# VectorE's statistics one by one among the row maxima, the moments' chain and GpSimd's power later

**Trace summary.** One profiled execution on the slowest core, in us unless ns is written; L12 is line 12 of the kernel. 1 busy time (PEld: TensorE's weight loads), 2 busy tenths in 40 slices (PEclk: granted clock), 3 DMA queues, 4 the chain that ended last, 5 costly groups with the idle time before them and its releaser, 6 DMA issues. The chain is left out here.

```text
span 1185.0 us, 35958 instructions
## 1 busy us (share of the span) xinstructions
PE 1038.8 (88%) x14846; PEld 501.6 (42%) x14846; DVE 885.4 (75%) x2426; ACT 725.5 (61%) x949; POOL 317.9 (27%) x467
## 2 busy tenths in 40 slices
PE   4558587897999999999999999999999999998393
PEld 2337233332444543544444444444354443265173
DVE  5426446777999999999999999999999992066153
ACT  4435354333776767767777777777776778824261
POOL 2730765221111210212211212111021121125645
PEclk9869899997999999999999999999999999999697
DMA  9464376235230320331130132031033000034462
GB/s 341 148 207 152 94 239 201 100 134 145 74 152 5 87 60 7 87 80 24 50 99 8 32 90 69 7 101 48 4 84 80 24 16 9 6 114 139 175 204 75
DMA packets 88783, 111.78 MB, mean 94 GB/s; under 512 B 30895, under 2 KB 72901, under 8 KB 88334
## 3 DMA queue, kind: packets, MB, share of 16 engines
q1 hardware_dynamic: 80256, 91.26, 25.7%
q0 software_dynamic: 6144, 16.28, 4.1%
q10 hardware_dynamic: 2220, 1.96, 0.6%
HBM read 58.56 MB, written 47.33 MB: 89 GB/s over the span
## 5 line engine op out<-in xcount | busy, mean ns | idle before, releaser
L1112 ACT ACTIVATE at_e<-at_s 128x1024 f32<-128x1024 f32 (+3 forms) x640 | 538.0, 895 | 207.7 <-PE at_s L1266 207.5
L590 DVE TENSOR_REDUCE pm<-at_b 128x1 f32<-128x512 f32 x714 | 468.9, 685 | 28.7 <-PE at_b L579 26.6
L579 PE MATMUL at_b<-k,q 96*32 96x512 bf16 (+3 forms) x4704 | 383.8, 353 | 14.4 <-DVE pm L591 5.0
L1266 PE MATMUL at_s<-q,k 99*32 99x512 bf16 (+3 forms) x5120 | 352.6, 349 | 4.7 <-ACT at_e L1112 3.4
L1239 PE MATMUL at_o<-at_e,v 128*32 128x512 f32 (+3 forms) x2560 | 299.6, 530 | 0.0
L1087 POOL TENSOR_SCALAR_AFFINE_SELECT at_e<-at_e 128x256 f32<-128x256 f32 x256 | 102.5, 406 | 595.8 <-ACT at_e L1112 592.8
L579 PEld LDWEIGHTS at_b<-k,q 96*32 96x32 bf16 x4704 | 132.3, 95 | 254.9 <-DVE pm L590 116.4
L591 DVE CUSTOM_DVE_ANT_0 at_junk<-at_b,maskneg 128x128 bf16<-128x128 f32 (+1 forms) x462 | 220.5, 485 | 17.3 <-issue 13.1
L1266 PEld LDWEIGHTS at_s<-q,k 99*32 99x32 bf16 x5120 | 139.6, 97 | 120.8 <-ACT at_e L1112 39.1
L1239 PEld LDWEIGHTS at_o<-at_e,v 128*32 128x32 f32 x2560 | 81.9, 111 | 42.9 <-ACT osb L1103 4.3
L691 POOL TENSOR_TENSOR AT<-pr_rest,AT 128x1024 bf16<-128x1024 f32 x16 | 34.2, 2136 | 66.6 <-ACT AT L742 66.6
(11 more groups left out here) (168 smaller groups left out, 892.6 us busy)
## 6 DMA issues: line engine op xcount, KB each, us to landing
slots<-empty SPq DMA_DIRECT2D x16, 520.0 KB, 7.7
f_xe<-slots SPq DMA_DIRECT2D x14, 520.0 KB, 8.4
q_parts<-AT SPq DMA_DIRECT2D x8, 768.0 KB, 3.6
q<-q_parts SPq DMA_DIRECT2D x32, 192.0 KB, 3.2
k_parts<-AT SPq DMA_DIRECT2D x8, 768.0 KB, 3.6
k<-k_parts SPq DMA_DIRECT2D x32, 192.0 KB, 3.4
f_we<-w_t SPq DMA_DIRECT2D x2, 2048.0 KB, 14.9
slot_rows<-f_ye SPq DMA_DIRECT2D x16, 256.0 KB, 2.1
```

What stands on the lines that cost most here:

```text
L579: last = pe.matmul(bank[q:q + cols, 0:width], m.Q[s][0:ROWS, w, h, t % BT * P + q:t % BT * P + q + cols], m.K[s][0:ROWS, c, h, 0:width], s ...
L590: return nc.vector.tensor_reduce(out, bank[:, 0:width], AX.X, ALU.max)
L1112: nc.scalar.activation(ex[n % ERING][:, 2 * half:2 * half + 2, off:WIN], score[half][:, :, off:WIN], ACT.Exp).then_inc(exp_done, 1)
L1266: last = pe.matmul(score[half][k:k + COLS, h, off:WIN], K[s][:, kb // BT, hh, key:key + COLS], Q[s][:, w, hh, off:WIN], start=True, stop=True)
```

**Timings so far.**

| what | us |
|---|---|
| time, median of 3 (1186.51 to 1188.15) | 1186.52 |
| the profiled execution's own time | 1186.89 |
| its span in the trace | 1185.0 |
| PE (TensorE) busy | 1038.8 (88%) |
| DVE (VectorE) busy | 885.4 (75%) |
| ACT (ScalarE) busy | 725.5 (61%) |
| POOL (GpSimd) busy | 317.9 (27%) |

**Reference program.**

```python
x = x + 0.5 * ffn(layernorm(x))       # 8 experts, top-1, 512 slots each
x = x + attention(layernorm(x))       # causal, 2 x 2048 tokens, 16 heads of 16
x = x + 0.5 * ffn(layernorm(x))

def layernorm(x, eps=1e-5):
    return (x - mean(x)) / sqrt(var(x) + eps)

def attention(x):
    q, k, v = x @ Wq.T, *split(x @ Wkv.T)
    sim = mask(q * dh ** -0.5 @ k.T)
    e = exp(sim - max(sim))
    return (e @ v / (sum(e) + 1e-8)) @ Wo.T
```

**Change tried.** In a block j that has a block j + 2, VectorE's four statistics operations stand one each behind the first maxima instead of together behind them; the chain of seven small operations (`combine`) that makes mean and variance of them stands behind the split of q and two more maxima instead of ahead of that split; the shift stands near the end of the block's maxima instead of right behind the split of k. GpSimd's power, which needs the chain, stands between the third parts of q and k instead of ahead of both.

```diff
--- before.py
+++ after.py
@@ -669,27 +669,34 @@
                 mo.shift(dve, j)
             for j in range(BLOCKS):
                 a, b, c = after[j]
+                follows = j + 2 < BLOCKS
+                if follows:
+                    dve.wait_ge(x_in[j + 2], 16 * BT)
+                for t in range(BT):
+                    maxima(j, min(t + 1, a - 1))
+                    if follows:
+                        mo.stats_of((j + 2) * BT + t)
                 maxima(j, a - 1)
-                if j + 2 < BLOCKS:
-                    moments(j + 2)
                 split(j, 0)
-                maxima(j, min(a + 2, a + b - 1))
+                maxima(j, a + 1 if a else 0)
+                if follows:
+                    mo.combine(dve, j + 2)
                 maxima(j, a + b - 1)
                 split(j, 1)
-                if j + 2 < BLOCKS:
+                maxima(j, a + b + c - 3)
+                if follows:
                     mo.shift(dve, j + 2)
                 maxima(j, a + b + c + (LAST_CHUNKS if j == BLOCKS - 1 else 0))
 
         @block.gpsimd
         def _(pool):
-            def third_parts(j):
+            def third_part(j, n):
                 s = j % 2
-                if j >= 2:
+                if j >= 2 and n == 0:
                     pool.wait_ge(stored[s], j // 2 * (dmas * 16))
-                for n in range(2):
-                    pool.wait_ge(part2[n], j + 1)
-                    nc.gpsimd.tensor_tensor(parts[:, s, n, 2, :], rest[:, s, n, :], parts[:, s, n, 1, :], ALU.subtract)\
-                        .then_inc(part3[n], 1)
+                pool.wait_ge(part2[n], j + 1)
+                nc.gpsimd.tensor_tensor(parts[:, s, n, 2, :], rest[:, s, n, :], parts[:, s, n, 1, :], ALU.subtract)\
+                    .then_inc(part3[n], 1)
 
             def gather(j):
 
@@ -709,9 +716,10 @@
             gather(3)
 
             for j in range(BLOCKS):
+                third_part(j, 0)
                 if j + 2 < BLOCKS:
                     mo.gpsimd(pool, j + 2)
-                third_parts(j)
+                third_part(j, 1)
                 if j + 4 < BLOCKS:
                     gather(j + 4)
 
```

**After the run.** The edit hardly moved the run time (+0.26%).

| what | before, us | after, us |
|---|---|---|
| time, median of 18 runs each | 1186.62 (1184.87 to 1190.68) | 1189.86 (1187.13 to 1193.06) |
| the profiled execution's own time | 1186.89 | 1190.29 |
| its span in the trace | 1185.0 | 1188.4 |
| PE busy | 1038.8 | 1042.0 |
| DVE busy | 885.4 | 888.1 |

The ratio is 1.0026 with a 95% interval of 1.0017 to 1.0036: the change makes the kernel slower by a quarter of a per cent.

What follows compares the result with a forecast made beforehand. TensorE sets the projection's pace, standing where VectorE's row maxima come late. Shorter first waits, new second waits and block 2's gain summed to about -0.2 us: 1186.3 us, 8 times in 10 between 1182.3 and 1189.0.

Steps and rivals of the forecast that it cites:

- up to 1.8 us of TensorE's wait behind the block of statistics, chain and split could go: Projection: TensorE's wait after VectorE's statistics, moments and split could shrink by 1.8 us in blocks 4 and 5, about 1.1 in block 3.
- the moved chain would meet GpSimd's third part and be held by it, with a second wait of 2 to 2.6 us: Blocks 3 to 5: chain held beside GpSimd's third part, about 2 us more on VectorE, second TensorE wait 2 to 2.6 us.
- block 2 would gain 0.4 to 1.5 us by the shift that is no longer held: Block 2: the later shift escapes GpSimd's hold, but the chain stands before the first maxima; 0.4 to 1.5 us gained.
- blocks 3 and 4 would lose 0.5 to 0.9 us each and block 5 nothing, the sum with block 2 about -0.2 us and the time 1186.3: Net over blocks 2 to 5: first waits cut, second waits added; sum about -0.2 us; chance of within 0.2% 0.55.
- without the hold the time would be 1182.3 us: Rival: chain not held by GpSimd, 1.8 + 1.8 + 1.0 us back less about 0.5; faster by over 0.2%, chance 0.27.

**Why the prediction was wrong: the mechanism was right, the fall of the clock was left out of its sum.**

The main cause of the slower time: **the change moved VectorE's chain of moments behind the split of q and let GpSimd start its third part without waiting for that chain, so the two meet, and GpSimd holds the chain for about 2 us in each of three blocks.** Shown by putting back either half alone, in one series with the kernel before (1186.50 us) and the change (1189.04). With GpSimd's order put back, the power ahead of the third parts and VectorE's list untouched, the kernel took 1177.78 us; with the chain put back ahead of the split of q and GpSimd's order untouched, 1178.93. The rest of the change is thus worth about 8.7 us; the overlap costs 11.3.

- *That up to 1.8 us of TensorE's wait behind the block of statistics, chain and split could go.* Right: in block 4 the wait of 2.72 us became 0.98.
- *That the moved chain would meet GpSimd's third part and be held by it, with a second wait of 2 to 2.6 us.* Right: the held operations ended within 0.04 us of the third part's end in blocks 3, 4 and 5, and the second waits were 1.71, 2.59 and 2.04 us. The Trainium skill says in "SBUF — State Buffer", section "Who interferes with whom", that a VectorE instruction with two inputs in SBUF contends with a GpSimd instruction that reads SBUF. In its section "Summary: rules for kernel authors" it says that the second of the two to issue is blocked until the first finishes. Block 5 agrees: a SCALAR_TENSOR_TENSOR that began 0.21 us behind the third part (229.48 against 229.27) took 1.98 us and ended with it. In blocks 3 and 4 the rows do not show that order: by their starts a TENSOR_TENSOR (2.31 us) and a SCALAR_TENSOR_TENSOR (2.40 us) had begun 0.13 and 0.22 us ahead of the third part that held them (188.20 against 188.33, 206.04 against 206.26).
- *That block 2 would gain 0.4 to 1.5 us by the shift that is no longer held.* Somewhat more, 2.14 us, but only 0.44 of it in TensorE's waits (1.97 before, 1.01 + 0.52 after). The other 1.70 goes with the fall of the clock behind the held shift (0.91 in that block before, 1.00 after), for which the forecast had no term.
- *That blocks 3 and 4 would lose 0.5 to 0.9 us each and block 5 nothing, the sum with block 2 about -0.2 us and the time 1186.3.* Here the prediction failed: its sum added up waits alone and put the clock behind the new waits at nothing. Measured from one start of ScalarE's copy of the values to the next, block 3 lost 0.91 us and block 5 0.53, but block 4 lost 3.81. Its waits alone are 0.85 us longer (0.98 + 2.59 against 2.72), as forecast; the other 2.96 us go with TensorE's clock, which behind the second wait was at its lower level (0.85 in that block's mean, 1.00 before): a product of eight matmuls took 1.92 us in place of 1.04, the transposes 1.97 in place of 1.09, and five steps in a row 2.87 us more than before. A second trace of the same kernel had the same fall, 22.75 us for the block; without the hold the block took 17.84 us at a clock of 1.00. The time came to 1189.86 us.
- The sum was also taken low. Its own terms, 1.0 to 1.8 us lost in blocks 3 and 4 and 0.4 to 1.5 gained in block 2, give -0.5 to +1.4, with +0.45 in the middle and not -0.2.
- *That without the hold the time would be 1182.3 us.* Its terms add up to 4.1 us less, or 1182.4. Right in direction and too small: with GpSimd's order put back the kernel took 1177.78. In its trace TensorE's waits in blocks 2 to 5 are 4.39 us less than in the kernel before (5.12 against 9.51), close to the forecast, and the four blocks are 7.23 us shorter (67.94 against 75.17). The rest of that goes with the clock: the falls in blocks 2 and 5, which the kernel before had, are gone. The remaining 1.5 us of the measured 8.7 lie outside these blocks and were not traced.

Waits and clock together make up the 3.11 us by which the four blocks are longer: TensorE's waits for maxima add up to 9.51 us before (1.97, 1.99, 2.72, 2.83) and 10.86 after (1.01 + 0.52, 1.00 + 1.71, 0.98 + 2.59, 0.80 + 0.21 + 2.04), 1.35 more, which is the upper end of the forecast's own terms; the other 1.8 are put down to the clock, 1.70 less in block 2 and 2.96 more in block 4. That block 2 gave back so much was luck for the forecast, which had counted on no clock there either.

**What to carry to other kernels.**

Before moving a small VectorE operation to a place where VectorE seems free, look at what GpSimd does in that stretch, not only at whether the operands are ready: four elements a row waited 2.3 us for a GpSimd operation that they had no data in common with. Where the overlap can't be avoided by place, order by a dependence: GpSimd's power, set ahead of its long operation, made GpSimd wait for the chain, and GpSimd, busy for 27% of the span, had the time to spare: with this order the kernel took 1177.78 us, the fastest of all that were run. And when a change makes a new wait of TensorE, price the clock behind it as well, as a term that may or may not come: in block 4 it cost 2.96 us, where the waits had grown by 0.85, and in block 3, behind a wait of 1.71 us, nothing.

**What the runs showed of the hardware that was not expected.**

- A held VectorE operation shows as busy, not as idle: in the changed kernel VectorE's busy time of block 4 rises from 13.74 to 16.05 us with nearly the same work (39 and 40 instructions). A mean duration far above its neighbours (427 ns for the third operation of the chain, where the two like it ahead of it take 159 and 165) is what gives it away, and then an end that falls together with the end of a GpSimd operation.
- Not every VectorE operation is held. The statistics, with one input in SBUF, took their usual 0.42 us in the middle of a third part (222.91 us, third part 221.79 to 223.94), maxima from PSUM 0.69, and the split with one input in PSUM 1.23 (171.26 us with the chain behind the split of k, third part 170.75 to 172.90).
- In block 4 a TENSOR_SCALAR with a single tensor input lasted 2.47 us and ended with the third part, though it had begun 0.30 us ahead of it, while GpSimd was still issuing an indirect DMA (205.25 to 206.25). In three other places a TENSOR_SCALAR of the chain that began late in such an issue took 0.37, 0.24 and 0.25 us instead of 0.17 and ended 0.02 to 0.04 us ahead of the issue's end (186.39 and 203.43 us in the kernel before, 202.30 with GpSimd's order put back), while one that began early in an issue took the usual 0.17 (185.56 us, kernel before). Whether the issue held it until the third part followed, 0.01 us behind, no run here shows.
- TensorE's clock does not fall behind every wait of that size. Before the change it fell behind waits of 1.97 and 2.83 us and not behind 1.99 and 2.72; with the change behind 2.59 and 2.04 and not behind 1.71; with the chain ahead of the split of q it fell behind one of 1.73 and not behind one of 1.86. In the two traces whose clock stayed at 1.00 through blocks 2 to 5 (GpSimd's order put back, and the chain behind the split of k) the longest waits were 1.00 and 1.84 us. So the length of a wait alone did not decide; what did stays open.
